# Cross-attention pair on eight cores: block-turned probabilities of all head groups through DRAM, inverse deviation by square root and reciprocal

**Trace summary.** One profiled execution on the slowest core, in us unless ns is written; L12 is line 12 of the kernel. 1 busy time (PEld: TensorE's weight loads), 2 busy tenths in 40 slices (PEclk: granted clock), 3 DMA queues, 4 the chain that ended last, 5 costly groups with the idle time before them and its releaser, 6 DMA issues.

```text
span 86.2 us, 1660 instructions; the slowest of 8 cores (82.4 to 86.2 us)
## 1 busy us (share of the span) xinstructions
PE 77.2 (90%) x482; PEld 58.2 (68%) x482; DVE 58.5 (68%) x141; ACT 48.5 (56%) x182; POOL 40.6 (47%) x61
## 2 busy tenths in 40 slices
PE   5999999999899999999999999955999999999400
PEld 5996959798589987469588269941259742699300
DVE  1001584999999989999998999980019514436990
ACT  6012457978549999999897992888042005500000
POOL 4980005541070897479997976488006000004370
PEclk9999999999999999999999999999569999999995
DMA  0999999899940000146355555454554300000033
GB/s 0 307 155 299 312 274 327 295 327 344 116 40 6 0 4 0 37 119 148 84 122 126 132 122 142 120 122 118 124 139 118 76 0 0 8 0 0 22 107 122
DMA packets 5194, 10.59 MB, mean 123 GB/s; under 512 B 1088, under 2 KB 1984, under 8 KB 5184
## 3 DMA queue, kind: packets, MB, share of 16 engines
q1 hardware_dynamic: 5184, 10.47, 46.4%
HBM read 6.01 MB, written 0.52 MB: 76 GB/s over the span
## 4 chain that ended last, share of the span: by engine, by line
PE 41%; SPq 22%; DVE 17%; issue 7%; DMA 4%; POOL 4%; POOLq 1%; ACT 1%; DVEq 0%
SPq L319 22%; PE bank L1042 8%; DMA pt<-blocks 4%; PE bank L852 4%; PE bank L1034 4%; PE bank L839 3%; DVE keys_lo L665 3%; PE bank L895 3%; POOL probs L357 3%; PE bank L1055 2%; PE bank L1008 2%; PE bank L1059 2%; PE bank L1057 2%; PE bank L870 2%; DVE neg_max L697 2%
## 5 line engine op out<-in xcount | busy, mean ns | idle before, releaser
L357 POOL TENSOR_TENSOR probs<-exps,inv_sums 128x512 f32<-128x512 f32 (+1 forms) x32 | 22.1, 718 | 12.4 <-DVE inv_sums L704 12.3
L503 ACT ACTIVATE exps<-bank,neg_max 128x154 f32<-128x154 f32 x64 | 24.4, 415 | 3.2 <-DVE neg_max L697 3.0
L503 ACT ACTIVATION_READ_ACCUMULATOR exps<-bank,neg_max 128x1 f32 x64 | 14.8, 232 | 0.0
L697 DVE TENSOR_REDUCE neg_max<-bank 128x2 f32<-128x308 f32 x32 | 13.8, 460 | 0.2
L579 DVE TENSOR_TENSOR cT_lo<-bank,cT_hi 128x512 fp32r<-128x512 f32 (+1 forms) x10 | 5.5, 580 | 9.7 <-ACT cT_hi L421 9.6
L421 ACT ACTIVATE cT_hi<-bank 128x512 fp32r<-128x512 f32 (+1 forms) x10 | 4.5, 521 | 10.6 <-PE bank L1042 10.6
L995 PE MATMUL bank<-keys_hi,qT_hi 128*128 128x308 f32 x32 | 10.0, 313 | 0.1
L999 PE MATMUL bank<-keys_hi,qT_lo 128*128 128x308 f32 x32 | 9.8, 306 | 0.3 <-DVE qT_lo L579 0.3
L997 PE MATMUL bank<-keys_lo,qT_hi 128*128 128x308 f32 x32 | 9.8, 307 | 0.0
L714 DVE STREAM_TRANSPOSE blocks<-probs 128x640 f32<-128x640 f32 x12 | 9.6, 822 | 0.2 <-POOL probs L357 0.2
L1042 PE MATMUL bank<-pt,v_main 128*64 128x512 f32 (+1 forms) x40 | 9.5, 601 | 0.0
(11 more groups left out here) (102 smaller groups left out, 161.2 us busy)
## 6 DMA issues: line engine op xcount, KB each, us to landing
pt<-blocks SPq DMA_DIRECT2D x48, 80.0 KB, 2.1
pt<-packed_dram SPq DMA_DIRECT2D x4, 512.0 KB, 11.5
wq_raw<-packed_dram SPq DMA_DIRECT2D x2, 512.0 KB, 11.7
wo_raw<-packed_dram SPq DMA_DIRECT2D x2, 512.0 KB, 15.3
blocks<-packed_dram SPq DMA_DIRECT2D x2, 256.0 KB, 5.6
x_cols<-packed_dram SPq DMA_DIRECT2D x2, 256.0 KB, 6.0
out_dram<-yT SPq DMA_DIRECT2D x4, 128.0 KB, 2.0
first<-packed_dram SPq DMA_DIRECT2D x1, 416.0 KB, 3.6
```

Of the source, the lines that this page charges most:

```text
L357: last = pool.tensor_tensor(dst, exps[:, s % RING, :, start:start + width], inv_sums[:, t, :].unsqueeze(2).broadcast_to([P, HG, width]), A ...
L503: last = act.activation(exps[:, s % RING, h, :], bank_of("scores", s, pair)[:, a * J:(a + 1) * J], ACT.Exp, bias=neg_max[:, t, h:h + 1], a ...
L697: dve.tensor_reduce(neg_max[:, t, 2 * pair:2 * pair + 2], two, AX.X, ALU.max, negate=True)\
```

**Starting point.**

- time, median of 3: 88.17 us (87.46 to 89.41)
- the profiled execution: its time, its span: 88.05 us, 86.2 us
- spans of the eight cores: 82.4 to 86.2 us
- PE busy: 77.2 us (90%)
- DVE busy: 58.5 us (68%)
- ACT busy: 48.5 us (56%)
- POOL busy: 40.6 us (47%)
- data moved: 10.59 MB

**Computes.**

```python
# x (4, 1024, 256), ctx (4, 154, 256)
# layer 0: one head of width 256
q, k, v = x @ Wq, ctx @ Wk, ctx @ Wv
y = softmax(q @ k.T / 16) @ v + x
# layer 1: 16 heads of 64, causal mask, post-norm
scores = (y @ W_Q).heads @ (ctx @ W_K).heads.T / 8 + triu(-1e9, k=1)
ctx1 = softmax(scores) @ (ctx @ W_V).heads
z = y + ctx1 @ W_O
out = (z - mean(z)) / sqrt(var(z) + 1e-5) * gamma + beta
```

**Patch.** Each shuffled tile of every group, the fourth included, now leaves for a DRAM buffer at once (`put`, one transfer a tile), and four transfers a group and range bring it back into the turned layout (`fetch`); group 3 comes back in two halves, tiles 0 and 1, then 2 and 3. The SBUF buffer of shuffled blocks has four slots of one tile, and a shuffle waits for the put that last read its slot. TensorE's `turn` and the copies after it are gone. The inverse deviation is a square root on ScalarE, after one early use of that function, and a reciprocal on VectorE. All orders and the banks are made anew.

```diff
--- before.py
+++ after.py
@@ -31,7 +31,8 @@
 MASKED = -1.0e9
 WARM = 7
 RING = 3
-SHUFFLED = 3
+SLOTS = 4
+SHUFFLED = 4
 RANGES = (((0, NT),), ((0, NT),), ((0, NT),), ((0, 2), (2, NT)))
 SUMS = ((0, 1), (2, 3))
 
@@ -41,68 +42,68 @@
...
-        scores 15 0, project 1 1, project 1 2, scores 15 1, attend 1 0, turn 12, turn 13, turn 14, project 3 3,
-        project 3 2, project 3 0, project 2 2, project 2 0, project 2 3, turn 15, attend 3 0, attend 3 1,
-        attend 2 0, project 3 1, project 7 0, project 2 1, project 6 1, project 7 1, project 4 1, project 5 0,
-        project 6 0, project 4 0, project 5 1, project 4 2, project 5 3, project 7 2, project 7 3, project 5 2,
-        project 6 2, project 4 3, project 6 3""",
...
+        scores 12 0, scores 12 1, scores 13 1, scores 13 0, scores 14 1, scores 15 1, attend 0 0, keep 1,
+        scores 14 0, attend 1 0, keep 0, project 0 0, scores 15 0, project 0 3, project 3 3, project 3 0,
+        project 1 1, project 2 1, project 3 2, project 2 3, project 3 1, project 0 2, project 0 1, project 1 3,
+        project 1 2, project 2 0, project 2 2, attend 2 0, attend 3 0, project 1 0, project 5 2, project 5 0,
+        project 5 1, project 6 0, project 7 0, project 6 1, project 4 0, project 4 1, project 7 1, attend 3 1,
+        project 4 3, project 4 2, project 5 3, project 6 3, project 7 3, project 7 2, project 6 2""",
...
-        move 0, move 1, move 2, store 0, store 1, store 2, store 3""",
+        put 0, put 1, put 2, put 3, put 4, fetch 0 0, put 5, put 6, put 7, fetch 1 0, put 8, put 9, put 10,
+        put 11, put 12, put 13, fetch 2 0, fetch 3 0, put 14, put 15, fetch 3 1, store 1, store 0, store 3,
+        store 2""",
...
@@ -192,8 +193,8 @@
             return sb(name + "_hi", shape, F32R), sb(name + "_lo", shape, F32R)
 
 
-        blocks = sb("blocks", [P, 2, BLOCKS, NT, HG + 1, TR])
-        early = blocks[:, :].rearrange("p g b t h n -> p (g b t h n)")
+        blocks = sb("blocks", [P, SLOTS, BLOCKS, HG + 1, TR])
+        early = blocks[:, :].rearrange("p s b h n -> p (s b h n)")
 
         def from_early(at, k, n):
             return early[:, at:at + k * n].rearrange("p (k n) -> p k n", k=k)
@@ -239,6 +240,9 @@
         result = yT[:, :, :].rearrange("p k n -> p (k n)").rearrange("p (t d) -> p t d", t=NT)
         zeros = result[:, 0, 0:P]
 
+        passage = [nc.dram_tensor(f"passage{g}", (BLOCKS, P, NT, (HG + 1) * TR), F32, kind="Internal").ap()
+                   for g in range(SHUFFLED)]
+
         ident = sb("ident", [P, P])
         neg_max0 = sb("neg_max0", [P, NT])
         sums0 = sb("sums0", [P, NT])
@@ -248,9 +252,9 @@
         inv_sums = sb("inv_sums", [P, NT, HG])
         stats = sb("stats", [P, NT, 6])
         mean_var = sb("mean_var", [P, NT, 2])
-        var_eps = sb("var_eps", [P, NT])
+        spread = sb("spread", [P, NT])
         rstd = sb("rstd", [P, NT])
-        minus_half = sb("minus_half", [P, 1])
+        eps = sb("eps", [P, 1])
 
         bank = [es.enter_context(nc.psum_tensor(f"bank{n}", [P, HALF], F32)) for n in range(len(BANK_USERS))]
 
@@ -261,14 +265,15 @@
         loaded = {name: sem(name + "_in") for name, _ in PACKED}
         affine_in = sem("affine_in")
         out_done = sem("out_done")
-        moved = [sem(f"moved{g}") for g in range(SHUFFLED)]
+        passed = [sem(f"passed{n}") for n in range(SLOTS)]
+        moved = [[sem(f"moved{g}_{r}") for r in range(len(RANGES[g]))] for g in range(SHUFFLED)]
 
         zeroed = sem("zeroed")
         ident_ready = sem("ident_ready")
         probs0_blank = sem("probs0_blank")
         keys_blank = sem("keys_blank")
         probs_blank = sem("probs_blank")
-        stats_ready, var_ready = sem("stats_ready"), sem("var_ready")
+        stats_ready = sem("stats_ready")
 
         sems = {(engine, kind): sem(f"{kind}_{engine}")
                 for engine, kind in sorted({(engine, item[0]) for engine, items in ORDERS.items() if engine != "sync"
@@ -308,24 +313,33 @@
             sp.dma_start(gamma_b[:, :], gamma.partition_broadcast(P)).then_inc(affine_in, 16)
             sp.dma_start(beta_b[:, :], beta.partition_broadcast(P)).then_inc(affine_in, 16)
 
-            def move(g):
-
-                for t in range(NT):
-                    sp.wait_ge(*done("shuffle", g * NT + t))
+            def put(s):
+
+                g, t = divmod(s, NT)
+                sp.wait_ge(*done("shuffle", s))
+                sp.dma_start(passage[g][:, :, t, :].rearrange("b p f -> p b f"),
+                             blocks[:, s % SLOTS].rearrange("p b h n -> p b (h n)")).then_inc(passed[s % SLOTS], 16)
+
+            def fetch(g, r):
+
+                tiles = range_tiles(g, r)
                 for item in readers_before(g):
                     sp.wait_ge(*done(*item))
-                for a in range(BLOCKS):
-                    for b in range(BLOCKS):
-                        sp.dma_start(pt[b * TR:(b + 1) * TR, g % 2, a], blocks[a * TR:(a + 1) * TR, g % 2, b])\
-                          .then_inc(moved[g], 16)
+                for s in range(g * NT + tiles.start, g * NT + tiles.stop):
+                    sp.wait_ge(passed[s % SLOTS], 16 * (s // SLOTS + 1))
+                for b in range(BLOCKS):
+                    sp.dma_start(pt[b * TR:(b + 1) * TR, g % 2, :, tiles].rearrange("p a t h n -> p a t (h n)"),
+                                 passage[g][b, :, tiles].rearrange("(a p) t f -> p a t f", a=BLOCKS))                      .then_inc(moved[g][r], 16)
 
             def store(t):
                 sp.wait_ge(*done("result", t))
                 sp.dma_start(out_v[t], result[:, t, :]).then_inc(out_done, 16)
 
             for kind, *at in ORDERS["sync"]:
-                if kind == "move":
-                    move(*at)
+                if kind == "put":
+                    put(*at)
+                elif kind == "fetch":
+                    fetch(*at)
                 elif kind == "store":
                     store(*at)
             sp.wait_ge(out_done, 16 * NT)
@@ -388,14 +402,6 @@
                 pool.wait_ge(*done("y_hi", m))
                 pool.tensor_tensor(yT_s[1][:, m, :], yT[:, m, :], yT_s[0][:, m, :].bitcast(F32), ALU.subtract)\
                     .then_inc(made["y_lo"], 1)
-
-            def inverse_deviation(t):
-
-                pool.wait_ge(*done("moments", t))
-                pool.tensor_scalar(var_eps[:, t:t + 1], mean_var[:, t, 1:2], EPS, None, ALU.add).then_inc(var_ready, 1)
-                pool.wait_ge(var_ready, done("rstd", t)[1])
-                pool.tensor_tensor(rstd[:, t:t + 1], var_eps[:, t:t + 1], minus_half[:, :], ALU.pow)\
-                    .then_inc(made["rstd"], 1)
 
             for kind, *at in ORDERS["gpsimd"]:
                 if kind == "norm":
...
@@ -529,8 +533,18 @@
                     .then_inc(made["attend_hi"], 1)
 
 
+            def root_table():
+
+                act.activation(spread[:, 0:1], eps[:, :], ACT.Sqrt).then_inc(made["root_table"], 1)
+
+            def deviation(t):
+                act.wait_ge(*done("moments", t))
+                act.wait_ge(*done("root_table"))
+                act.activation(spread[:, t:t + 1], mean_var[:, t, 1:2], ACT.Sqrt, bias=eps[:, :])\
+                    .then_inc(made["deviation"], 1)
+
             act.wait_ge(zeroed, 3)
-            act.activation(sums0[:, 0:1], minus_half[:, 0:1], ACT.Exp)
+            act.activation(sums0[:, 0:1], eps[:, 0:1], ACT.Exp)
             for kind, *at in ORDERS["scalar"]:
                 if kind == "keys0_out":
                     keys0_taken(*at)
...
@@ -706,12 +724,12 @@
             def shuffle(s):
                 g, t = divmod(s, NT)
                 dve.wait_ge(*done("norm", s))
-                if t == 0 and g >= 2:
-
-                    dve.wait_ge(moved[g - 2], 16 * BLOCKS * BLOCKS)
-                elif s < RING:
+                if s >= SLOTS:
+
+                    dve.wait_ge(passed[s % SLOTS], 16 * (s // SLOTS))
+                if s < RING:
                     dve.wait_ge(probs_blank, RING)
-                dve.transpose(blocks[:, g % 2, :, t].rearrange("p b h n -> p h b n"),
+                dve.transpose(blocks[:, s % SLOTS].rearrange("p b h n -> p h b n"),
                               probs[:, s % RING, :].rearrange("p (h b n) -> p h b n", h=HG + 1, b=BLOCKS))\
                    .then_inc(made["shuffle"], 1)
 
@@ -758,6 +776,10 @@
                 dve.scalar_tensor_tensor(centred[:, t, :], sums_of(t), mean_var[:, t, 0:1], gamma_b[:, :],
                                          ALU.subtract, ALU.mult).then_inc(made["centre"], 1)
 
+            def inverse_deviation(t):
+                dve.wait_ge(*done("deviation", t))
+                dve.reciprocal(rstd[:, t:t + 1], spread[:, t:t + 1]).then_inc(made["rstd"], 1)
+
             def scale_and_shift(t):
                 dve.wait_ge(*done("rstd", t))
                 dve.wait_ge(*done("centre", t))
@@ -766,7 +788,7 @@
 
             dve.memset(zeros, 0.0).then_inc(zeroed, 1)
```

(85 more changed lines are left out.)

**Estimate beforehand.** TensorE was taken to bound the kernel through most of the span. Gains of 3.6 us (hole and clock), 2.2 us and 0.7 us made 6.5 us; less 1 us for late fetches, 88.2 - 5.5 = 82.7 us, range 79.8 to 86.5.

**After the run.** The edit cost 16.2% of the run time.

| | before | after |
|---|---|---|
| time, median | 88.79 us (87.46 to 89.93, 4 runs) | 102.88 us (101.64 to 103.55, 4 runs) |
| ratio | | 1.162, 95% interval 1.135 to 1.189 |
| profiled execution: time, span | 88.05, 86.2 us | 103.38, 101.2 us |
| PE busy in the span | 77.2 us | 79.3 us |
| data moved | 10.59 MB | 17.13 MB |

The account below looks back on a forecast made before the run.

Parts of the forecast that it names:

- The price of a transfer: Way through DRAM: a transfer lands 2.1 us after issue, a tile needs two in a row; last half group about 9 us.
- about 14 us of TensorE work behind the last scores: Kernel's end: this work was to cover the last half group's shuffle, put, four issues and landing, about 9 us by estimate.
- the hole of 1.9 us: TensorE's stand before group 1's attend, put on the transfers of the blocks; most of its 1.9 us was expected to go.
- the low clock of 1.7 us: After the hole before group 1's attend, TensorE runs at granted clock 0.72, costing 1.7 us; most was expected to go.
- the turns leave TensorE, 2.2 us: Group 3's turns on TensorE, four times 0.44 us and a fifth transpose each, go: about 2.2 us saved.
- the end gets 0.7 us shorter: Behind TensorE's end: tiles 0 and 1 normed during projections of 2 and 3, two short steps replacing the 0.57 us power.
- the sum: All expected gains over the whole kernel together, 6.5 us, before 1 us was taken off for fetches a little late.
- The strongest way to the other side: Small-piece puts take 5 us or more, hold up slots and fetches; TensorE stands before three attends; 90 us; slower 0.08.

**Why the prediction was wrong.**

The forecast was 82.7 us, 5.5 us faster; measured were 102.9 us against 88.8 us before. The main cause: each probability now crosses the core's 16 DMA engines twice (a put from SBUF to DRAM, a fetch back) and for four groups instead of three, 10.5 MB (36 transfers of 320 or 160 KB) instead of 3.9 MB (48 of 80 KB). All are issued by SyncE in one row; nine of the 16 puts are issued while a fetch is under way and land in 8.3 to 10.5 us, and the next fetch waits for them. With each fetch cut to a quarter of its bytes, and every wait, order and issue kept, the kernel took 85.8 us, 0.979 of the kernel before, and the puts landed in 3.1 us instead of 8.4 us.

- **The price of a transfer, 2.1 us from issue to landing and about 3 us for a put or a fetch: the step that failed.** The 2.1 us was the median landing of a transfer of 80 KB in engines that were about half busy. Puts of 320 KB with nothing ahead do land in 2.6 to 3.2 us, as the first four of the changed kernel show. The three that follow the first fetch, 1.3 MB, take 9.0 to 10.5 us. The bytes were never divided by a rate: in that stretch, from 46 to 54 us, the engines are full and move 253 GB/s, so the fetch and the three puts, 2.3 MB, need 9 us. The Trainium skill, "DMA: Bandwidth & Descriptors", Queues, rings and completion order, says that each DMA engine takes the descriptors of a ring in order; the trace agrees so far as puts with no fetch ahead land in about 3 us and those behind one in 8.3 us or more. One put, issued 0.7 us before the first fetch, took 5.8 us, so a transfer right behind may slow one down too; that was not varied.
- **The chain of transfers sets the attends.** An attend is TensorE's work on one group's turned probabilities. Group 0's fetch is issued at 42.9 us, then three puts; group 1's fetch at 56.15 us, then six puts; the fetches of group 2 and of half of group 3 from 69.8 us, then two puts; the last fetch at 84.7 us. Each fetch waits until the last of its puts has landed. With group 0's fetch alone cut to a quarter the second and the third attend came 5.1 and 5.5 us sooner (medians of the eight cores), and the time was 96.8 us, 1.124 of the kernel before instead of 1.162. With the second attend put behind the last scores, and eight slots for shuffled tiles instead of four, the last shuffle ended 13 us sooner, but the third attend (group 2's) started only 1.1 us sooner (medians), and the kernel took 102.7 us: nothing gained. Eight slots alone gave nothing either (101.7 to 103.9 us).
- **That about 14 us of TensorE work behind the last scores cover the last half group: the wrong comparison.** The work was there, but the transfers of groups 1 and 2 came late first, and group 3's work queued behind them. The span can be told in three pieces. The attend of group 2 starts at 79.56 us instead of 71.26 us, where the kernel before has it after both attends of group 3: 8.3 us. From there to TensorE's end it took 9.4 us before (71.26 to 80.7 us) and takes 16.3 us (79.56 to 95.8 us), as both attends of group 3 and their projections now stand behind it, with a wait of 1.9 us and matmuls at half clock from 92 to 94 us: 6.9 us. What follows TensorE's end is 5.4 us instead of 5.5 us. The sum is 15.1 us, against 101.2 - 86.2 = 15.0 us of span. The row of the kernel before from which this is counted:

```profile
71.26 1.09 PE L1034 MATMUL bank<-pt,v_tail 32*64 32x512 f32 x8
```

  With the passage for groups 0 to 2 alone, in the old orders and with group 3 still turned by TensorE, the kernel took 94.8 us (1.083): about half of the loss comes with the route. The other half came when group 3 took it too, in the orders made for that, and these two were not separated. With the bytes of group 3 cut to a quarter the kernel still took 99.2 us (1.155), so by medians and by ratios less than half of that other half went with those bytes.
- **That the hole of 1.9 us and the low clock of 1.7 us go: the reverse came.** TensorE waited 12.3 us for fetches instead of 1.9 us for the old moves. It stood from about 57 to 64.8 us, 7.7 us of that for a fetch; from about 61 to 71 us the granted clock was at half. The attend behind it took 1.98 + 3.68 us; the same shapes took 1.09 + 1.94 us at full clock. So TensorE was busy 79.3 us instead of 77.2 us with 2.2 us of work less.
- **That the turns leave TensorE, 2.2 us, and the end gets 0.7 us shorter.** The first was right as work and bought nothing. The second was mis-sized: the part behind TensorE's last matmul fell from 5.5 to 5.4 us. Square root and reciprocal took 0.3 and 0.15 us instead of 0.22 and 0.57 us, but tiles 2 and 3 share a bank and still end the kernel together, and tiles 0 and 1 were normed under the projections of 2 and 3 before, too (from 78.03 us on, with TensorE busy to 80.7 us), so that part of the forecast gain was never there.
- **Even with a quarter of the fetched bytes the sum was too high:** about 1.8 us were gained (0.979) instead of 6.5 us. In that profile TensorE was busy 75.4 us, 1.8 us less than before; on its slowest core it stood 2.7 us for the load of x, which the kernel before did not do. How far that is chance was not tried.
- **The strongest way to the other side** named late puts and three waiting attends, which is what happened, but it blamed small pieces, priced it at 90 us and gave it 8%. With puts in pieces of 2560 B instead of 640 B the kernel took 101.6 us. The Trainium skill, "DMA: Bandwidth & Descriptors", Specifications, gives 512 B as the least transfer for full rate; that 640 B cost little agrees. Nor was it the reading of DRAM: with every fetch read from SBUF instead the kernel took 100.5 us (1.157), and TensorE waited 13.8 us for fetches.

Full engines did not always move the same: 237 GB/s from 60 to 70 us, 324 GB/s while the inputs were loaded (10 to 20 us), both at a share of 0.99. The windows put this on the fetches (last two columns: share of the DMA engines, which the profile can count above 1, and GB/s). The first is of puts alone, the second of a fetch under way, the third of the old moves in the kernel before:

```profile
34.00:36.00 2.00, 2.00 (x14) 1.74 (x13) 2.00 (x5) 2.00 (x11) 0.28 (x1) 1.00 0.90 284
...
60.00:62.00 2.00, 0.00 (x0) 0.00 (x0) 0.00 (x0) 0.00 (x0) 0.24 (x1) 0.70 1.00 209
...
37.00:41.00 4.00, 3.87 (x24) 3.55 (x24) 4.00 (x11) 4.00 (x20) 3.49 (x4) 1.00 0.57 136
```

Divided by the share, that is 316, 209 and 239 GB/s. So a fetch keeps the engines longer than a put of the same bytes. Neither the length of the put's pieces nor the fetch's reads from DRAM explain it. Fetches and moves each write only 32 of the 128 partitions, while a put reads all of them; no run varied that, and the cause stays open. A second queue, or puts let ahead of the fetch, was not tried either.

**What to carry to other kernels.**

Fewer and larger transfers take load off the issuing engine, not off the DMA engines: add up the bytes that pass between a result and its use, divide them by the rate that the trace shows for full engines and that kind of transfer, and count what is queued ahead. The landing time of a small transfer in half-empty engines is no price for a large one. And before work that needs no transfer is given one, as group 3's turns were here, ask what TensorE is to do while the other transfers are late.

**What was unexpected of the hardware.**

A put of the same 320 KB landed in 2.6 to 3.2 us with no fetch near and in 8.3 to 10.5 us behind one. Issuing slows as well when the engines are full: a put's issue takes 0.36 us otherwise, up to 1.7 us in the changed kernel and 3.8 us with eight slots. And SBUF as source was no faster than DRAM: group 0's four fetches of 320 KB took 4.98 us to issue from SBUF and 1.77 us from DRAM (median landing of such a fetch 5.5 and 6.8 us), and the fetch with the three puts behind it took 12.8 and 13.0 us.
